# Token attention's causal mask added by VectorE in PSUM, and more filler products in the head

**Profile.** How to read it: one execution, slowest core, us unless ns; L and a number is a source line. 1 busy time by engine, 2 the same in 40 slices (tenths; PEclk the granted TensorE clock), 3 DMA queues, 4 the chain that set the end, 5 groups by cost and what they waited for, 6 DMA issues and landing times.

```text
span 547.4 us, 11633 instructions; the slowest of 8 cores (546.7 to 547.4 us)
## 1 busy us (share of the span) xinstructions
PE 523.1 (96%) x4486; PEld 402.9 (74%) x4486; DVE 373.5 (68%) x701; ACT 343.6 (63%) x681; POOL 215.3 (39%) x234
## 2 busy tenths in 40 slices
PE   8889999999999988999999999999999999999897
PEld 6678887787754557788899888997754598566685
DVE  3895657656765547677777666674667589739985
ACT  4476665566556766777776666566476575339785
POOL 4454544445315553333232222235120439107933
PEclk9999999999999999999999999999999999999999
DMA  7942221222100000000000000020370000001300
GB/s 210 298 141 54 78 60 60 65 60 78 46 6 6 1 2 0 1 1 2 1 1 2 1 1 1 0 80 1 86 245 0 1 1 1 2 1 34 122 1 19
DMA packets 12430, 24.23 MB, mean 44 GB/s; under 512 B 4320, under 2 KB 5944, under 8 KB 11992
## 3 DMA queue, kind: packets, MB, share of 16 engines
q1 hardware_dynamic: 12376, 23.49, 14.4%
HBM read 22.95 MB, written 0.28 MB: 42 GB/s over the span
## 4 chain that ended last, share of the span: by engine, by line
PE 73%; DVE 11%; ACT 3%; issue 3%; PEldq 3%; DMA 2%; POOL 1%; PEld 1%; SPq 1%; POOLq 0%; DVEq 0%; ACTq 0%
PE ps L316 11%; PE ps L317 10%; PE ps L318 10%; PE ps L1015 6%; PE ps L714 5%; PE ps L691 5%; DVE moe_hl L312 4%; PE ps L726 3%; PE ps L702 3%; PEldq L441 3%; DMA X<-in_x 2%; POOL prob L2309 1%; PE ps L829 1%; PE ps L671 1%; PE ps L837 1%
## 5 line engine op out<-in xcount | busy, mean ns | idle before, releaser
L2373 POOL TENSOR_SCALAR prob<-prob,rsum 128x128 f32<-128x128 f32 (+3 forms) x64 | 47.8, 747 | 117.5 <-DVE rsum L1612 117.5
L312 DVE TENSOR_TENSOR pTl<-ps,pTh 128x512 fp32r<-128x512 f32 (+2 forms) x96 | 50.3, 551 | 46.2 <-ACT pTh L2123 46.0
L1953 ACT ACTIVATE uT<-ps,gshift,grstd 128x1024 f32<-128x1024 f32 (+1 forms) x32 | 36.8, 1150 | 43.5 <-PE ps L714 43.4
L2291 POOL TENSOR_TENSOR prob<-prob,sum 128x512 f32<-128x512 f32 x32 | 34.3, 1072 | 69.9 <-DVE sum L1453 67.7
L2123 ACT ACTIVATE pTh<-ps 128x512 fp32r<-128x512 f32 (+2 forms) x96 | 43.6, 489 | 24.8 <-PE ps L1015 24.3
L2114 ACT ACTIVATE prob<-ps,nmax 128x128 f32<-128x128 f32 (+3 forms) x64 | 47.5, 743 | 8.3 <-DVE nmax L1606 8.2
L312 DVE TENSOR_TENSOR moe_hl<-moe_h,moe_hh 128x512 fp32r<-128x512 f32 x48 | 47.8, 1021 | 7.3 <-ACT moe_hh L2195 5.5
L1606 DVE TENSOR_REDUCE nmax<-ps 128x1 f32<-128x128 f32 (+3 forms) x64 | 47.9, 748 | 0.2 <-PE ps L1005 0.2
L1435 DVE TENSOR_REDUCE max<-ps 128x8 f32<-128x512 f32 x32 | 22.0, 688 | 37.7 <-PE ps L691 37.6
L1015 PE MATMUL ps<-ident,prob 128*128 128x128 f32 x288 | 43.2, 277 | 0.9 <-POOL prob L2373 0.8
L1015 PEld LDWEIGHTS ps<-ident,prob 128*128 128x128 f32 x288 | 33.1, 141 | 10.2 <-POOL prob L2373 6.4
(11 more groups left out here) (355 smaller groups left out, 1375.8 us busy)
## 6 DMA issues: line engine op xcount, KB each, us to landing
xwin<-in_xwin SPq DMA_DIRECT2D x32, 256.0 KB, 2.7
moe_w<-in_moe_w SPq DMA_DIRECT2D x2, 2048.0 KB, 13.3
X<-in_x SPq DMA_DIRECT2D x4, 512.0 KB, 8.2
moe_cb<-rows SPq DMA_DIRECT2D x4, 512.0 KB, 7.3
wqkvT<-in_wqkv SPq DMA_DIRECT2D x1, 1536.0 KB, 12.1
moe_w<-in_moe_w SPq DMA_DIRECT2D x2, 512.0 KB
taps<-in_taps SPq DMA_DIRECT2D x1, 928.0 KB
wmaskf<-in_wmask SPq DMA_DIRECT2D x1, 512.0 KB
```

Of the source, the lines that this page charges most:

```text
L312: return eng.tensor_tensor(dst, whole, high.bitcast(F32), ALU.subtract)
L1953: act.activation(dst.rearrange("p h s q -> p s h q"), src.rearrange("p u (m h q) -> p (u m) h q", h=H0, q=QB), ACT.Identity, bias=gshift[: ...
L2373: pool.tensor_scalar(pr, pr, rsum2[:, s % 4:s % 4 + 1], 1.0, ALU.mult, ALU.mult).then_inc(nm_done, 1)
```

**Old kernel.**

- time, median of 2 runs: 549.31 us (549.29 to 549.34)
- profiled execution: 549.16 us, its span on the slowest core 547.4 us
- busy over the span: TensorE 523.1 us (96%), VectorE 373.5 (68%), ScalarE 343.6 (63%), GpSimd 215.3 (39%)
- 0 to 20 us: TensorE 18.05, VectorE 8.51, ScalarE 8.28
- 216 to 230 us (first tiles): TensorE 12.81, VectorE 10.53, ScalarE 9.60
- 230 to 255 us (first half of the tokens): TensorE 25.00, VectorE 17.51, ScalarE 17.70
- 290 to 330 us (second half): TensorE 40.00, VectorE 27.97, ScalarE 24.30
- 330 to 372 us (second half): TensorE 42.00, VectorE 28.78, ScalarE 24.73
- mask products: 64, first at 215.8 us, last at 369.9 us, 14.6 us busy
- chain that ended last, shares: TensorE 73%, VectorE 11%, ScalarE 3%
- granted TensorE clock, all cores: 0.998 to 1.000

**Task.**

```python
qkv = (x @ w_qkv).reshape(b, n, 3, H, c)
q, k, v = (qkv[0], qkv[1], qkv[2])          # after a transpose
attn = jnp.einsum('bhqc,bhkc->bhqk', q, k) * SCALE
causal_mask = jnp.triu(jnp.ones((n, n), dtype=bool), k=1)
attn = jnp.where(causal_mask, -jnp.inf, attn)
attn = jax.nn.softmax(attn, axis=-1)
out = jnp.einsum('bhqk,bhkc->bhqc', attn, v)
```

**Patch.** TensorE no longer adds the mask: the product of the identity with `cmask` goes, with the rounded identity that it read. Instead VectorE adds `cmask` (now float32) to the last 128 keys of the scores in PSUM, waits for that addition, and takes the maximum. The wait for the masks moves from TensorE to VectorE. In the head, the unread products go from 8 to 15 ahead of the first group mean, from 2 to 4 behind the first and from 3 to 6 behind the second.

```diff
-        cmask = sb("cmask", [P, P], F32R)
-        identr = sb("identr", [P, P], F32R)
+        cmask = sb("cmask", [P, P])
...
                 pe.wait_ge(fill_done, 1)
-                warm_up(8)
+                warm_up(15)
                 for step in range(2):
                     group_means(0, FIRST, step)
-                    warm_up(2 + step)
+                    warm_up(4 + 2 * step)
...
-                pe.wait_ge(masks_ready, 1)
...
-                        last = c + w == keys
-                        in_parts(pe, dst, qh[:, p, qs], ql[:, p, qs], xh[:, c:c + w], xl[:, c:c + w], stop=not last)
-                        if last:
-                            mm = pe.matmul(dst[:, w - P:w], identr[:], cmask[:], start=False, stop=True)
+                        mm = in_parts(pe, dst, qh[:, p, qs], ql[:, p, qs], xh[:, c:c + w], xl[:, c:c + w])
                     mm.then_inc(sc_mm, 1)
...
             def stage3(k):
                 wait_loaded(dve, 2)
+                dve.wait_ge(masks_ready, 1)
...
                 def maxima(s):
                     wait(dve, sc_mm, s + 1)
+                    hf, g, t = tile_of(s)
+                    w = (t + 1) * P // (hf + 1)
+                    own = ps[:, s % 4 if hf == 0 else 2 * (s % 2) + 1, w - P:w]
+                    link(dve.tensor_tensor(own, own, cmask[:], ALU.add))
                     dve.tensor_reduce(nmax2[:, s % 8:s % 8 + 1], scored(s), AX.XY, ALU.max, negate=True).then_inc(mx_done, 1)
...
-                        act.activation(identr[:], ident[:], ACT.Copy)
                         act.activation(cmask[:], cmaskf[:], ACT.Copy).then_inc(masks_ready, 1)
```

**Forecast.** The prediction took token attention to be bound by TensorE, busy without a gap from 230 to 372 us. It summed 549.3 + 3.9 (head) - 3.6 (token attention) = 549.6 us, range 544.5 to 555.5.

**Outcome.** New time over old: 1.0106, so slower.

The changed kernel takes 555.08 us (median of 7, 554.97 to 555.25) against 549.26 us for the kernel before beside it: 1.0106 times, 95% interval 1.0094 to 1.0119, or 5.8 us more. Its profiled execution has a span of 553.2 us.

What follows compares the result with a forecast made beforehand.

Steps and rivals of the forecast that it cites:

- the head: Head: extra fillers delay the first scores by 4.85 us, of which about 3.9 us reaches VectorE's stream; +3.9 us.
- the fourteen records ahead of the first group mean: Head: seven extra filler calls before the first mean, 3.3 us, all delaying the chain since the mean's inputs were ready.
- the two stretches that the forecast quotes: Head: four filler records take 1.11 us and six take 1.54, so one was put at about 0.235 us.
- token attention, forecast -3.6 us: Token attention: 64 mask products save 7.2 us; 3.6 comes back in the second half, the first half nets nothing.
- the 3.6 us there to be eaten by longer waits: Token attention, first half: the saving of 3.6 us is cancelled by TensorE's longer waits for probabilities.
- 68 to 70% load: Token attention: VectorE's load, to which 64 additions of about 0.31 us add 20 us; room in the second half.
- What a product is worth: Token attention: each mask product costs TensorE 0.11 us, its own time plus an unhidden weight load; 7.2 us for 64.
- The rival for a slower end: Token attention, first half: 0.31 us twice per 16 waits, once per other tile; about 15 us, 561 us; over 2% slower: 0.06.

**Why the prediction was right in its range and wrong in a step.**

The forecast was 549.6 us with a range of 544.5 to 555.5, within 2%; the kernel takes 555.08 us. The time lies 0.4 us inside the upper end. That it lies inside is owed to the width of the range: the sum behind the forecast is 5.5 us short, 4.4 of it in one step. Measured by when the store of the output is issued (544.3 us before, 550.2 after), the slower kernel is 3.9 us from the products nobody reads in the head and 2.0 us from the mask additions in token attention. Below, "four tiles" is one round of token attention's first half, the tiles of 128, 256, 384 and 512 keys.

- **The main cause, first part: the head, 3.9 us.** The forecast said that the unread products stand in TensorE's program order ahead of the first image's scores, that these scores come 4.85 us later, and that 3.9 us of it reach the rest, because VectorE had 0.94 us to spare. With the new counts alone in the kernel before, the store was issued 3.9 us later. So the mechanism was right, and the size came out because two errors cancelled. The first scores came 4.1 us later with the new counts alone and 4.3 us in the changed kernel (medians of the cores: 13.9, 18.0 and 18.2 us). The term that was too large is that of the fourteen records ahead of the first group mean: put at 3.3 us, they moved that mean by 2.7 us in the changed kernel (7.2 to 9.9 us). That the mean's inputs were ready when the old unread products ended held on the core that the forecast looked at; on two of the eight cores of the kernel before they came 0.3 and 0.6 us after the last unread record's turn. Nor did one record cost the same throughout: the two stretches that the forecast quotes give (1.54 - 1.11) / 2 = 0.215 us each and not 0.235, and at the start of the run the first six to fourteen records lie 0.43 us apart, the later ones 0.22, with the turn at another time on every core. The granted clock reads 1.00 all the while, so the reason stays open. On the other side, VectorE had only 0.0 to 0.5 us to spare on seven of the eight cores and not 0.94: the slowest core, on which the forecast was worked out, had got the other images late (its statistics of them began at 17.47 us, the median core's at 16.7).
- **The main cause, second part, and the step that failed: token attention, forecast -3.6 us, measured +2.0.** The forecast had the first half of the tokens cost nothing on balance, "the 3.6 us there to be eaten by longer waits". It cost 4.4 us (54.8 to 59.2 us): four tiles went from 6.99 to 7.59. The forecast saw that TensorE already waited for probabilities there and that an addition lies in that loop, but it only cancelled a gain against it and did not follow the loop. The chain of waits after the change shows a round through VectorE, GpSimd, TensorE, ScalarE and back, with two of four additions on it, those of 128 and 384 keys, each 0.33 us. Without them the round is 6.93 us, 0.06 under TensorE's time, so 2 x 0.33 - 0.06 = 0.60 us came out. The proof is by place: with the mask on VectorE in the second half and for sixteen tiles of the first, and the old counts in the head, four tiles took 6.94 us when the sixteen additions were those off this round, and 7.59 when they were those on it. The 6.94 is also the round without its additions, measured; so even additions that cost nothing could have won only about 0.06 us in four tiles there.
- **VectorE's load.** "68 to 70% load" was taken as room in the second half, and rightly so. But load did not decide the first half: with either set of sixteen additions VectorE was busy for 5.5 us of four tiles, and the half took 55.0 or 59.2 us.
- **What a product is worth.** Forecast 0.11 us each from two starts; where TensorE sets the pace, four tiles of the second half lose 0.42 us, 0.105 each. The price was right (64 x 0.11 is 7.0, not the 7.2 of the forecast). The second half gained 2.6 us (98.3 to 95.7) and not 3.6, because its first eight tiles gain nothing (21.25 and 21.39 us): TensorE's weight loads wait there 1.4 us for probabilities, where the kernel before has no such wait.
- **The rival for a slower end** (the addition twice in each of 16 waits and in every other tile once, 15 us, 561 us) had the right place and too large a size: two additions count in four tiles, sixteen in the half, and not six and forty-eight.

By the Trainium skill, page "Perfetto Trace Analysis", section "Optimizing Scalar/DVE Operations", a VectorE operation on PSUM has an overhead of its own of about 125 ns of engine time, and about twice this in the profile. The trace lies near the first figure and under the second: the maximum over 128 keys takes 0.28 us and over 512 keys 0.68, so 384 more take 0.40 and about 0.15 us is left that is no element's. If the same holds for the addition, which no run here splits up, about half of its 0.29 us is that fixed part; the product that it replaces cost 0.105 us in all.

**What to carry to other kernels.**

Where the bottleneck engine's weight loads already wait regularly for another engine, the loop behind those waits can be nearly as long as the engine's own work (here 6.93 of 6.99 us); follow one round of it through every engine's program order before adding to it, and count which of the additions stand on it, for a busy share of 70% says nothing of that. Move work by place, not by kind: the mask on VectorE gains 2.6 us in the half where TensorE sets the pace, and costs 4.4 us in the half where the round does. With the mask on VectorE in the second half alone and the old counts in the head, the kernel took 547.03 us, 2.2 less than before the change. Unread products ahead of the first real one are paid for once that one's inputs are there: twelve more cost 3.9 us.

**What the runs showed of the hardware that was not expected.**

**An instruction fetch during the last store goes with a longer end.** Seven kernels were traced: the two of the change and five between them. The end, from the issue of the store of the output to the last instruction, took 2.4 to 2.6 us in four of them, 3.5 in two and 4.4 in one. In those with 3.5 the trace has one packet of 8,192 bytes of the second instruction queue during the store, on each of the eight cores, and in that with 4.4 one of 16,384 bytes of the first, again on all eight; in the other four none. For one with 3.5 (mask additions in the second half and for 256 and 512 keys of the first), core 5, 540.5 us to the end:

```profile
q1 hardware_dynamic: 144, 0.26, 17.4%
q14 instruction: 1, 0.01, 0.5%
...
out<-XO SPq DMA_DIRECT2D x1, 256.0 KB, 3.0
```

The seven kernels differ in their number of instructions, which is the likely reason why some have such a packet there and some not; then an edit anywhere could move the time by 1 to 2 us. So compare by the time of the last store's issue too. That the packet delays the store is read from this coincidence in seven kernels, and no run puts one there on purpose. By the Trainium skill, page "Runtime: NRT & Kernel Launch", section "Instruction fetch mechanics", the sequencer fetches its instructions in blocks of 16 KiB by a DMA queue of its own, and the cost is mostly hidden; the trace agrees on queues of their own and, in one of the two, on the size (37 packets, 0.61 MB, in the kernel with a 4.4 us end); the other has 8 KiB packets, and at the end of the kernel, if the reading above is right, the cost is not hidden.

**TensorE's clock can fall in the head, in one core.** In the same kernel (additions in the second half and for 256 and 512 keys of the first) the slowest core has a span of 548.4 us, 3.4 us above the median of the others. Windows of its TensorE (busy, records, granted clock, DMA share, GB/s):

```profile
26.00:28.00 2.00, 0.00 (x0) 0.97 0.90 304
28.00:30.00 2.00, 1.45 (x10) 0.50 0.86 289
30.00:32.00 2.00, 2.00 (x48) 0.68 0.23 82
```

Before that, TensorE had waited 2.9 us for GpSimd's probabilities. Then the granted clock is 0.50, the level of 1.2 GHz, and from 32 us on it is 1.00 again; another core of the same execution shows 1.00 in all three stretches. With the old filler counts, 22 of 76 executions (all kernels together) had their slowest core more than 1.4 us above the median core; with the new counts none of 12. So the later start of the head may keep that wait short and the clock up. That is argued, not shown: the clock was looked at stretch by stretch in one such execution. As a purchase it would not pay: 3.9 us always, against 1.5 to 5 us in about three executions of ten.
